# Loading the transposed context without its doubled rows, and a new order of the first stages of an attention kernel

**Profile.** One profiled execution on the slowest core, in us unless ns is written; L12 is line 12 of the kernel. 1 busy time (PEld: TensorE's weight loads), 2 busy tenths in 40 slices (PEclk: granted clock), 3 DMA queues, 4 the chain that ended last, 5 costly groups with the idle time before them and its releaser, 6 DMA issues.

```text
span 121.6 us, 2319 instructions; the slowest of 8 cores (119.5 to 121.6 us)
## 1 busy us (share of the span) xinstructions
PE 111.3 (92%) x823; PEld 107.3 (88%) x823; DVE 84.2 (69%) x216; ACT 69.3 (57%) x153; POOL 47.1 (39%) x59
## 2 busy tenths in 40 slices
PE   6994599989999989999999999999999999999940
PEld 6983489968999879999999999988999999999940
DVE  0714367858467862995998777962786899578892
ACT  4010447299659867779776577333458666554530
POOL 7624002729925999999423441530000000000221
PEclk9999869999999999999999999999999999999997
DMA  3999998959996000000000000000000000000002
GB/s 99 188 259 290 314 323 218 288 142 318 378 350 255 7 8 0 0 0 0 5 0 0 0 5 0 0 0 3 5 0 0 0 0 5 0 0 3 0 0 86
DMA packets 4917, 10.79 MB, mean 89 GB/s; under 512 B 789, under 2 KB 2730, under 8 KB 4778
## 3 DMA queue, kind: packets, MB, share of 16 engines
q1 hardware_dynamic: 4762, 10.63, 28.6%
q10 hardware_dynamic: 144, 0.02, 0.1%
HBM read 10.39 MB, written 0.26 MB: 88 GB/s over the span
## 4 chain that ended last, share of the span: by engine, by line
PE 69%; ACT 8%; DMA 8%; POOL 4%; DVE 4%; issue 3%; SPq 1%; POOLq 1%; DVEq 0%; ACTq 0%
PE ps L935 51%; DMA y_raw<-ctxT 8%; PE ps L1015 4%; PE ps L985 4%; POOL w_lo L443 3%; PE ps L1051 2%; PE ps L955 2%; PE ps L996 1%; PE ps L1085 1%; PE ps L1038 1%; PE ps L1055 1%; ACT prob L508 1%; ACT L545 1%; DVE acc L880 1%; ACT yn L478 1%
## 5 line engine op out<-in xcount | busy, mean ns | idle before, releaser
L443 POOL TENSOR_TENSOR w_lo<-w_raw,w_hi 128x512 fp32r<-128x512 f32 x22 | 28.6, 1329 | 15.7 <-ACT w_hi L482 15.6
L779 DVE SCALAR_TENSOR_TENSOR h_lo<-ps,colp,h_hi 128x256 fp32r<-128x256 f32 x32 | 14.0, 479 | 10.8 <-ACT h_hi L564 10.7
L564 ACT ACTIVATE h_hi<-ps,colp 128x256 fp32r<-128x256 f32 x32 | 13.5, 474 | 7.7 <-PE ps L935 7.3
L572 ACT ACTIVATE sg<-ps,colp 128x256 f32<-128x256 f32 x32 | 13.5, 472 | 6.9 <-PE ps L935 6.7
L935 PE MATMUL ps<-xT_hi,w_hi 128*128 128x256 f32 x64 | 17.0, 288 | 0.3 <-ACT xT_hi L552 0.2
L935 PE MATMUL ps<-h_hi,w_hi 128*128 128x256 f32 x64 | 16.7, 284 | 0.0
L935 PE MATMUL ps<-xT_hi,w_lo 128*128 128x256 f32 x64 | 16.7, 282 | 0.0
L935 PE MATMUL ps<-h_hi,w_lo 128*128 128x256 f32 x64 | 16.5, 280 | 0.0
L935 PE MATMUL ps<-w_hi,a_hi 128*128 128x256 f32 x56 | 14.5, 280 | 0.0
L935 PE MATMUL ps<-w_lo,a_hi 128*128 128x256 f32 x56 | 14.4, 280 | 0.0
L463 POOL TENSOR_TENSOR a_lo<-aa,a_hi 128x256 fp32r<-128x256 f32 x2 | 1.5, 738 | 33.4 <-ACT a_hi L583 33.4
(11 more groups left out here) (142 smaller groups left out, 237.3 us busy)
## 6 DMA issues: line engine op xcount, KB each, us to landing
w_raw<-w_ffn SPq DMA_DIRECT2D x6, 768.0 KB, 12.5
y_raw<-ctxT SPq DMA_DIRECT2D x3, 400.0 KB, 9.6
w_raw<-w_ffn SPq DMA_DIRECT2D x1, 1024.0 KB, 7.6
wa<-w_att SPq DMA_DIRECT2D x3, 256.0 KB, 7.3
yn_raw<-ctx SPq DMA_DIRECT2D x1, 672.0 KB, 11.2
yn_raw<-ctx SPq DMA_DIRECT2D x1, 576.0 KB, 11.5
y_raw<-ctxT SPq DMA_DIRECT2D x1, 402.0 KB, 11.1
wa<-w_att SPq DMA_DIRECT2D x1, 320.0 KB, 8.2
```

Source lines behind the costliest of these rows:

```text
L443: nc.gpsimd.tensor_tensor(w_lo[s][:, mat(m)], w_raw[s][:, mat(m)], f(w_hi[s][:, mat(m)]), ALU.subtract).then_inc(w_split_lo[s], 1)
L564: nc.scalar.activation(h_hi[:, n % 2, c, :], ps[:, H_BANKS[n % 3], c * TOK:c * TOK + TOK], ACT.Identity, bias=colp[:, BU + C * k + c:BU + ...
L572: nc.scalar.activation(sg[:, n % 2, c, :], ps[:, G_BANKS[n % 2], c * TOK:c * TOK + TOK], ACT.Silu, bias=colp[:, BG + C * k + c:BG + C * k ...
L779: nc.vector.scalar_tensor_tensor(out=h_lo[:, n % 2, c, :], in0=ps[:, H_BANKS[n % 3], c * TOK:c * TOK + TOK], scalar=colp[:, BU + C * k + c ...
```

**Timings so far.**

| what | value |
|---|---|
| time, median of 2 runs | 124.02 us (124.0 to 124.04) |
| the profiled execution's own time | 123.34 us |
| its span, slowest core | 121.6 us |
| PE busy | 111.3 us (92%) |
| DVE, ACT, POOL busy | 84.2, 69.3, 47.1 us |
| chain that ended last | PE 69%, ACT 8%, DMA 8%, POOL 4%, DVE 4% |
| PE busy in 44 to 80 us | 35.78 of 36 us |
| PE busy in 12 to 18 us | 4.45 of 6 us |

**Reference program.**

```python
def layer(x, y):                          # x: 2048 x 256, y: 1601 x 192, fp32
    xn = layernorm(x)
    q, k, v = xn @ Wq + bq, y @ Wk + bk, y @ Wv + bv
    attn = softmax(q @ k.T / sqrt(32))    # over the 1601 keys
    x = x + tanh(g_xattn) * (attn @ v @ Wo + bo)
    xf = layernorm(x)
    for j in range(2):                    # two rounds, 6 experts (top 2) + 2 shared units
        gate = xf @ router_W[j] + router_b[j]
        w = softmax(gate where it is among the top 2 of gate + gate_bias[j])
        z = sum_e w[e] * expert(e, xf) + shared(xf)
        xf = rmsnorm(xf + z) * norm_w[j]
    return x + tanh(g_ffn) * xf
```

**Change tried.** The context's transposed rows come in two arrays, 128 rows (ctxT) and 64 rows (ctxB) instead of 64 doubled ones; the second is loaded on ScalarE's queue. The high part of the 64 rows is written twice from there. Which half of the partitions holds what is changed: the product (B, YB) now contracts z high, lying twice, with y high and y low; (E, YE) contracts z low and the bias rows with y high. There are still five score products per block and tile. In the first stages the second part of the attention weights is loaded ahead of context block 0, ScalarE no longer copies block 1 ahead of its part of q, GpSimd makes the high parts of blocks 0 and 1, the q products go column half by column half, the score blocks of both tiles alternate, and 22 in place of 26 warm-up products open the kernel. GpSimd makes 5 in place of 6 weight splits ahead of the second layernorm.

```diff
-PASSES = ((A, Y), (A_LO, Y), (A, Y_LO), (B, YB), (E, YE))
+PASSES = ((A, Y), (A_LO, Y), (A, Y_LO), (E, YE), (B, YB))
-BEFORE_NORM = 6
+BEFORE_NORM = 5
-SCORE_ORDER = [(0, 0), (0, 1), (0, 2), (1, 0), (0, 3), (1, 1), (1, 2), (1, 3)]
+SCORE_ORDER = [(0, 0), (1, 0), (0, 1), (1, 1), (0, 2), (0, 3), (1, 2), (1, 3)]
-WARM_START, WARM_GAP, WARM_NORM = 26, 3, 16
+WARM_START, WARM_GAP, WARM_NORM = 22, 3, 16
# SyncE: loads
-                sp.dma_start(y_raw[:, 2 * lo:2 * hi], ctxT[:, 2 * lo:2 * hi]).then_inc(ld_y[b], 16)
+                sp.dma_start(y_raw[:, 2 * lo:lo + hi], ctxT[:, lo:hi]).then_inc(ld_y[b], 16)
             attention_weights(0)
+            attention_weights(1)
             context_block(0)
-            attention_weights(1)
             context_block(1)
# GpSimd: high parts
-            nc.gpsimd.tensor_copy(yk[:, Y:YB + 1, lo:hi], raw_block(0)).then_inc(y_hi[0], 1)
+            nc.gpsimd.memset(tri[:], 0.0).then_inc(zeroed, 1)
+            nc.gpsimd.memset(wp[:], 0.0).then_inc(zeroed, 1)
             pool.wait_ge(lnT_mm, C)
             nc.gpsimd.memset(u32[:], 0.0).then_inc(zeroed, 1)
+            for b in (0, 1):
+                lo, hi = SB[b]
+                pool.wait_ge(ld_y[b], 16)
+                nc.gpsimd.tensor_copy(yk[:, Y, lo:hi], raw_block(b)[:, 0]).then_inc(y_hi[b], 1)
+                pool.wait_ge(ld_yb[b], 16)
+                nc.gpsimd.tensor_copy(yk[0:DR, YB::2, lo:hi], raw_block(b)[0:DR, 1:2].broadcast_to([DR, 2, hi - lo])).then_inc(y_hi[b], 1)
# ScalarE
+            act.wait_ge(ld_x, 16)
+            for b, (lo, hi) in enumerate(SB):
+                nc.scalar.dma_start(y_raw[0:DR, lo + hi:2 * hi], ctxB[:, lo:hi]).then_inc(ld_yb[b], 16)
             act.wait_ge(lnT_mm, 1)
             nc.scalar.copy(xn_t[:, 0, :], ps[:, LN_BANKS[0], 0:TOK]).then_inc(lnT_act, 1)
-            context_high(1)
...
             keys_high(A)
-            context_high(2)
             keys_high(B)
             keys_high(E)
+            context_high(2)
             context_high(3)
             rows_high(0)
-            act.wait_ge(ld_rows, 16)
-            nc.scalar.activation(tanh_g[:], rowp[:, R_G:R_G + 2], ACT.Tanh).then_inc(tanh_done, 1)
# VectorE: low parts; the first half of a block, then the rest of it
-                nc.vector.tensor_tensor(yk[0:DR, YE, lo:hi], raw_block(b)[0:DR, 1], f(yk[0:DR, YB, lo:hi]),
-                                        ALU.subtract).then_inc(ye_lo, 1)
+            def context_low_b(b):
+                lo, hi = SB[b]
+                dve.wait_ge(y_hi[b], 2)
+                nc.vector.tensor_tensor(yk[DR:P, YB, lo:hi], raw_block(b)[0:DR, 1], f(yk[0:DR, YB, lo:hi]),
+                                        ALU.subtract).then_inc(yb_lo, 1)
-            context_low(0)
...
-            context_low(1)
...
             keys_low(A, slice(0, P), A_LO)
-            context_low(2)
-            keys_low(B, slice(DR, P), B)
+            context_low_a(0)
+            keys_low(E, slice(0, DR), E)
             keys_low(E, slice(ONE_LO, ONE_LO + 1), E)
-            context_low(3)
+            context_low_b(0)
+            for b in (1, 2, 3):
+                context_low_a(b)
+                context_low_b(b)
-            for t, b in SCORE_ORDER[:5]:
+            for t, b in SCORE_ORDER[:6]:
                 bank_max(t, b)
             neg_max(0)
# TensorE: scores
-            for b in (0, 1):
-                scores(0, b, range(last - 1))
-            for b in (0, 1):
-                scores(0, b, (last - 1, last))
-            scores(0, 2, every)
-            scores(1, 0, every)
-            scores(0, 3, every)
-            for b in (1, 2, 3):
-                scores(1, b, every)
+            for t in range(TILES):
+                scores(t, 0, range(last - 1))
+            for n in (last - 1, last):
+                for t in range(TILES):
+                    scores(t, 0, (n,))
+            for t, b in SCORE_ORDER[2:]:
+                scores(t, b, every)
```

More of the change, by code:

```diff
@@ L135, in wait, with build @@
         eng.wait_ge(sem, value)
-def build(nc, x, ctxT, ctx, w_att, b_o, w_ffn, cols, rows, w_router, b_down, norm_rows, out):
+def build(nc, x, ctxT, ctxB, ctx, w_att, b_o, w_ffn, cols, rows, w_router, b_down, norm_rows, out):
     with ExitStack() as stack:
@@ L278, in build @@
         ld_y = [sem(f"ld_y{b}") for b in range(len(SB))]
+        ld_yb = [sem(f"ld_yb{b}") for b in range(len(SB))]
         ld_yn = [sem(f"ld_yn{h}") for h in range(2)]
@@ L284, in build @@
             "zeroed", "ident_done", "warm_done", "pads_done", "tri_done", "half_done", "one_rows", "twos", "small_hi", "small_lo"))
-        y_lo, ye_lo, yn_split_hi, yn_split_lo = (sem(n) for n in ("y_lo", "ye_lo", "yn_split_hi", "yn_split_lo"))
+        y_lo, yb_lo, yn_split_hi, yn_split_lo = (sem(n) for n in ("y_lo", "yb_lo", "yn_split_hi", "yn_split_lo"))
         y_hi = [sem(f"y_hi{b}") for b in range(len(SB))]
@@ L376, in _ @@
                 first += WMATS[s] * MAT
-                if s == 1:
-                    sp.dma_start(w_rows[:], norm_rows.broadcast_to([P, ROUNDS * D])).then_inc(ld_norm, 16)
+            sp.dma_start(w_rows[:], norm_rows.broadcast_to([P, ROUNDS * D])).then_inc(ld_norm, 16)
             ot = out.rearrange("(p t) d -> p t d", t=TILES)
@@ L407, in _ @@
                 ln_root(0, t)
-            lo, hi = SB[0]
-            pool.wait_ge(ld_y[0], 16)
-            nc.gpsimd.tensor_copy(yk[:, Y:YB + 1, lo:hi], raw_block(0)).then_inc(y_hi[0], 1)
+            nc.gpsimd.memset(tri[:], 0.0).then_inc(zeroed, 1)
+            nc.gpsimd.memset(wp[:], 0.0).then_inc(zeroed, 1)
             pool.wait_ge(lnT_mm, C)
             nc.gpsimd.memset(u32[:], 0.0).then_inc(zeroed, 1)
-            nc.gpsimd.memset(tri[:], 0.0).then_inc(zeroed, 1)
-            nc.gpsimd.memset(wp[:], 0.0).then_inc(zeroed, 1)
+            for b in (0, 1):
[4 more added lines that the diff above has]
+                nc.gpsimd.tensor_copy(yk[0:DR, YB::2, lo:hi], raw_block(b)[0:DR, 1:2].broadcast_to([DR, 2, hi - lo])).then_inc(y_hi[b], 1)
             pool.wait_ge(zeroed, 6)
@@ L473, in context_high @@
                 act.wait_ge(ld_y[b], 16)
-                nc.scalar.copy(yk[:, Y:YB + 1, lo:hi], raw_block(b)).then_inc(y_hi[b], 1)
+                nc.scalar.copy(yk[:, Y, lo:hi], raw_block(b)[:, 0]).then_inc(y_hi[b], 1)
+                act.wait_ge(ld_yb[b], 16)
+                nc.scalar.copy(yk[0:DR, YB::2, lo:hi], raw_block(b)[0:DR, 1:2].broadcast_to([DR, 2, hi - lo])).then_inc(y_hi[b], 1)
             def rows_high(h):
@@ L533, in _ @@
             exponent(1)
+            act.wait_ge(ld_rows, 16)
+            nc.scalar.activation(tanh_g[:], rowp[:, R_G:R_G + 2], ACT.Tanh).then_inc(tanh_done, 1)
             sets_high(0, 2)
@@ L640, in _, with context_low_a @@
                 nc.vector.tensor_scalar(var[:, 0, t:t + 1], mv[:, 0, t, 1:2], LN_EPS, None, ALU.add).then_inc(ln_var, 1)
-            def context_low(b):
+            def context_low_a(b):
                 lo, hi = SB[b]
@@ L654, in _ @@
             nc.vector.tensor_copy(xn_t[:, 1, :], ps[:, LN_BANKS[1], 0:TOK]).then_inc(lnT_dve, 1)
-            dve.wait_ge(one_rows, 1)
-            context_low(0)
             dve.wait_ge(ld_cols, 16)
@@ L679, in neg_max @@
             def neg_max(t):
-                dve.wait_ge(s_max, (5, 8)[t])
+                dve.wait_ge(s_max, (6, 8)[t])
                 nc.vector.tensor_reduce(rmax[:, t:t + 1], bmax[:, t, :], AX.X, ALU.max).then_inc(s_max4, 1)
@@ L689, in probs_low, with weight_sum, total @@
                                         ALU.subtract).then_inc(t_dve, 1)
-            def inverse(t):
+            def weight_sum(t):
+                return u32[:, t, SUM_COL:SUM_COL + 1]
+            def total(t):
                 one = slice(t, t + 1)
-                total = u32[:, t, SUM_COL:SUM_COL + 1]
                 dve.wait_ge(s_exp, 2 * t + 2)
@@ L697, in inverse @@
                     dve.wait_ge(zeroed, 6)
+                nc.vector.tensor_scalar(weight_sum(t), rsum[:, one], rsum2[:, one], None, ALU.add).then_inc(sum_done, 1)
+            def inverse(t):
+                one = slice(t, t + 1)
+                dve.wait_ge(sum_done, t + 1)
+                nc.vector.reciprocal(rinv[:, one], weight_sum(t)).then_inc(inv_done, 1)
+                dve.wait_ge(inv_done, t + 1)
+                if t == 0:
                     dve.wait_ge(tanh_done, 1)
[L699 to L702, removed]
                 nc.vector.tensor_scalar(scale_out[:, one], rinv[:, one], tanh_g[:, 0:1], None, ALU.mult).then_inc(gate_done, 1)
@@ L735, in normed @@
                                         ALU.subtract, ALU.mult).then_inc(ln_done, 1)
-            for t, b in SCORE_ORDER[:5]:
+            for t, b in SCORE_ORDER[:6]:
                 bank_max(t, b)
             neg_max(0)
-            for t, b in SCORE_ORDER[5:]:
+            for t, b in SCORE_ORDER[6:]:
                 bank_max(t, b)
@@ L746, in _ @@
             probs_low(0, 3)
-            inverse(0)
+            total(0)
```

(27 more changed lines are left out.)

**Effect.** The edit cost 4.3% of the run time.

The changed kernel takes 129.6 us (median) against 124.1 us of the kernel before, a ratio of 1.043 with a 95% interval of 1.039 to 1.047. The profiled execution took 129.66 us, its span on the slowest core (core 2) is 127.8 us, and the eight cores spread from 123.1 to 127.8 us where they stood between 119.5 and 121.6.

A forecast was written before the change was run, and what follows sets the result against it. VectorE was to become the limit once z ran sooner: first exponent 1.4 us earlier, at most 0.22 us at the transposes, 1.6 us in sum, a little more if q came early: 124.0 - 1.8 = 122.2 us, between 120.9 and 123.3.

The forecast's parts named there:

- VectorE's work behind z: From the last z part's copy (about 13.6 us) to the first exponent: 8.6 us, so 22.2 us; before, 23.66.
- the gain of 1.8 us: Whole kernel: 1.6 us summed, a little more if q comes early, taken as 124.0 - 1.8 = 122.2 us.
- The z products were to run from 10.2 to 13.2 us: TensorE ahead of 24 us: with ScalarE's block 1 copy gone, z runs then instead of 13.55 to 18.07 us.
- the way to a slower kernel: 64-row loads land late, TensorE idles within z or scores at the lower clock: about 1 us more; slower by over 2%, 0.03.
- Everything behind the first exponent should move with it.: Stages after the first exponent: they keep their order and move with its 1.4 us earlier start.
- In the feed-forward rounds TensorE is full and nothing changes.: Feed-forward part: TensorE is already full there, so the change gains nothing in it.
- the first exponent near 22.2 us: End of VectorE's work behind z: the exponent starts at 22.2 us instead of 23.66, 1.4 us sooner.
- the wait at the transposes behind the second layernorm: Earlier layernorm root on GpSimd gives TensorE at most the 0.22 us it idles there; warm-up products fill the rest.

**Why the prediction was wrong.**

It said 122.2 us, and the kernel takes 129.6, against 124.1 before. Two of its steps failed and make up the 5.5 us of loss: VectorE's work behind z (z being the product of q and the key weights) was summed as if no other engine could hold it up, 3.0 us, and z itself was taken to start earlier than before, where it could not, 2.5 us. With both taken out the kernel was even with the one before, so the gain of 1.8 us that had been forecast wasn't reached either; the last two steps below bear on that.

**The main cause: VectorE was to do what is left behind the last z part (two low parts of z, seven of the context, six maxima, two small steps) in 8.6 us.** It took 11.3 us on the slowest core (16.48 to 27.78), 2.7 us more, since one low part took 3.31 instead of 0.57 us on each of the eight cores. This operation subtracts two SBUF operands and began 0.28 us after GpSimd had begun its own 3.15 us subtraction in SBUF. With GpSimd's operation held back until VectorE's low parts were done, all else as in the changed kernel, the low part took 0.58 us and the kernel 126.6 instead of 129.6 us. In the kernel before, VectorE's last low part had ended at 20.32 us, 0.2 us ahead of GpSimd's operation; the new order put the last two low parts at its start and behind it. GpSimd's operation in the kernel before:

```profile
20.54 3.09 POOL L423 TENSOR_TENSOR yn<-yn_raw,yn 128x1344 fp32r<-128x1344 f32 x1 [9.96 <-ACT yn L478]
```

The 8.6 us themselves came out: with the wait and the late start both removed it was 8.6 us from the copy's end, 12.75 us, to the exponent, 21.33. That is in part luck, as six maxima took 2.98 us where 3.42 were put down, and the gaps between the low parts, which the sum left out, made up for it. The Trainium skill has this rule (SBUF — State Buffer, section Who interferes with whom): a VectorE instruction with two SBUF inputs contends with a GpSimd instruction that reads SBUF, and whichever starts first holds the shared ports. For these operations the traces agree in both directions: on a core where VectorE came first it was GpSimd's operation that grew, from 3.1 to 3.27 us; and six maxima, which read PSUM, took their usual 2.98 us beside it.

**The z products were to run from 10.2 to 13.2 us.** They ran from 13.3 to 16.1 on the slowest core and from 11.1 to 14.0 on the best. The forecast took ScalarE's copy of the transposed x as ready as early as before. But the new loads are issued on ScalarE's queue ahead of that copy, after a wait for x, 3.0 to 4.0 us of issuing; and the table load, which had run unseen at 1.2 us, now stood behind them, at 7.7 on the slowest core. With one small copy ahead of the wait the table load was back at 1.2 us, the q products started at 7.3 to 8.5 instead of 8.9 to 9.5 us, and one execution took 127.0 us. The Trainium skill (ScalarE: Activation LUTs, section What ACT_TABLE_LOAD costs) gives 1,283 ns for the load and about 2.66 us for a whole switch; the trace agrees with the first, 1.28 us, but the copy follows it after 0.02 us, so that at most 1.3 us were lost by it here; without it the q products started some 1.1 us sooner.

**The clock.** The forecast named the idle TensorE with a low clock as the way to a slower kernel, at 125.0 us, but put it down to rows that land late. They didn't: the 64 rows of the first block had landed and were copied by 13.36 us, those of the second by 14.63, and VectorE first used them at 17.42. It was ScalarE's copy of the transposed x that came late: after waits of 1.4 to 1.7 us the q products ran at the lower level, 1.2 GHz, on three of eight cores (3.4 to 3.6 us for what takes 1.97; the other five waited 1.0 to 2.0 us and kept the full clock, so the length of this wait alone doesn't decide it, and what does wasn't tried). These three cores reach the feed-forward part at 49.9 to 50.2 us, the others at 47.1 to 48.4. As the metric is the slowest core, one such core sets it. With the loads on SyncE's queue and GpSimd held back, both at once, the kernel took 124.1 us, even with the kernel before (ratio 1.003, 0.998 to 1.009).

**"Everything behind the first exponent should move with it."** It didn't quite. The scores of both tiles are done before the first exponent starts (26.69 against 27.78 us on the slowest core), where they used to end behind it (25.38 against 23.66). So TensorE idles 1.8 to 3.2 us ahead of the transposes, where it idled about 0.4, and on six of the eight cores they then take 2.5 to 3.0 instead of 1.61 us.

**"In the feed-forward rounds TensorE is full and nothing changes."** With five splits ahead of the second layernorm GpSimd has 13 to make back to back behind it instead of 11, 16.3 to 16.8 instead of 13.8 us, and VectorE's low part of the activations, which used to fall on the last of them and take 1.1 us, took 3.67 us on the slowest core, alone of the eight. Two cores that entered the part at 50.18 and 50.10 us ended at 127.8 and 126.2 us, the first with a low part of 3.67 us and the second with 1.15: it costs such a core some 1.5 us. The fifth split ahead of the layernorm bought 0.22 us at most. With six splits again, the loads on SyncE's queue and GpSimd held back, the low part took 1.1 us on all cores and one execution took 122.4 us, near the forecast figure; but the kernel before took 123.4 us on that chip, so the gain was 1.0 us and not the 1.8 that had been forecast.

What was right: the first exponent near 22.2 us (21.4 to 22.1 on all cores once GpSimd waits, the loads are off ScalarE's queue and x is in time), and that the wait at the transposes behind the second layernorm, 0.22 us, would go.

**What to carry to other kernels.**

Before an operation of VectorE with both inputs in SBUF is moved, look in the timeline at what GpSimd does at its new place, and price a meeting at what is left of GpSimd's whole operation, or of several where they follow one another without a gap; an operation that reads PSUM can be put there instead, as the maxima were here. Loads issued on a compute engine's queue take that engine's time, and push its first table load behind them unless something small is run first. With eight cores, ask of each wait on a transfer what its latest core does: waits of 1.0 to 2.0 us in TensorE were harmless on five cores and went with 1.5 us lost to the clock on three.

**What the runs showed of the hardware that was not expected.**

VectorE's wait isn't bounded by one GpSimd instruction. On core 2 of the changed kernel the weight splits take some 1.27 us each and follow one another without a gap, and the low part that came at 61.82 us was let through at the end of the group, 64.94 us, having waited past two boundaries. Core 5 in the same stage, where the low part came 1.95 us after its group's start (1.90 us on core 2), had it through in 1.15 us, and there the group of four took longer:

```profile
59.80 5.51 POOL L446 TENSOR_TENSOR w_lo<-w_raw,w_hi 128x512 fp32r<-128x512 f32 x4
...
61.75 1.15 DVE L824 TENSOR_TENSOR a_lo<-aa,a_hi 128x512 fp32r<-128x512 f32 x1
```

So between back-to-back operations either engine can get the ports, and that decides on 2.5 us. By what, these traces don't show. The arrival doesn't decide it: with both edits (the loads on SyncE's queue and GpSimd held back) the low part came 0.69 us into a split on two cores, and took 3.67 us on one and 1.16 us on the other. The issue of the four small loads on ScalarE's queue took 3.0 to 4.0 us in all, so 0.75 to 1.0 us each, about twice the 0.4 us that the first load on that queue took; why wasn't tried.
